# New step orders, a first chunk in plain float32 and ten staging places in a four-stage conditioned transformer kernel

### Which function is being tuned?

```python
# x (32, 128, 512), cond (32, 512), mask (32, 128); LN is layernorm without weights
shift, scale, gate = split(silu(cond) @ ada_w + ada_b, 3)
n = where(mask, LN(x) * (1 + scale) + shift, 0)
y = gelu(n @ ssm_w1 + ssm_b1) @ ssm_w2 + ssm_b2 + gelu(n @ bwd_w1 + bwd_b1) @ bwd_w2 + bwd_b2   # SSM, 2 x 512 wide
x = x + gate * where(mask, y, 0)
shift, scale, gate = split(silu(cond) @ ffada_w + ffada_b, 3)
n = LN(x) * (1 + scale) + shift
x = x + gate * (gelu_tanh(n @ ff_w1 + ff_b1) @ ff_w2 + ff_b2)          # FF, 1024 wide
shift, scale = split(cond @ wt_attn + bt_attn, 2)
n = (LN(x) * ln1_w + ln1_b) * (1 + scale) + shift
q, k, v = n @ wq + bq, n @ wk + bk, n @ wv + bv                        # 16 heads of 32
x = x + softmax(q @ k.T / sqrt(32)) @ v @ wo + bo                      # ATT
shift, scale = split(cond @ wt_ffn + bt_ffn, 2)
n = (LN(x) * ln2_w + ln2_b) * (1 + scale) + shift
x = x + gelu(n @ w1 + b1) @ w2 + b2                                    # FFN, 2048 wide
```

### What does the change do?

All five order strings are new. `STAGING` goes from 5 to 8, with 10 places early (`STAGING_PLACES` 7 to 10), and the ring of gelu outputs from 3 to 4 places. Chunk 0 (`PLAIN = 1`) is computed in plain float32 from the staged weight itself, 4 matmuls of 256 columns and one of 512 columns for each of two tiles, without a split of its weight, its tokens or its gelu output for this use. The splitting of weights 0 and 1 in two column halves (`SPLIT`) goes. The gate rows leave in one transfer instead of four and come back in another layout.

```diff
-STAGING = 5
+STAGING = 8
-H_RING = 3
+H_RING = 4
-SPLIT = 2
+PLAIN = 1
-EARLY_UNITS, STAGING_PLACES = 40, 7
+EARLY_UNITS, STAGING_PLACES = 40, 10
 PE_STEPS = """
-warm:0 warm:1 warm:2 warm:3 warm:4 warm:5 warm:6 warm:7 turn:0@0 quarter:0 warm:8 warm:9 warm:10 warm:11 quarter_turn:0 warm:12 warm:13 quarter:1
-warm:14 warm:15 warm:16 warm:17 quarter_turn:1 quarter:2 turn:1@1 warm:18 warm:19 quarter_turn:2 warm:20 quarter:3 warm:21 warm:22 warm:23 warm:24
-warm:25 warm:26 quarter_turn:3 m1_block:0@2 m1_block:1 m1_block:2 warm:27 warm:28 warm:29 warm:30 m1_block:3 m1_start:0 m1_start:1@3 m1:0 m1:1 m1:2@0
-warm:31 warm:32 warm:33 warm:34 m2_start:0 m1:3@1 m2:0 m2_start:1 m2:1 m2_start:2 m2:2 m2_start:3 m2:3 m1:4@2 m1:5@3 m1:6@0 turn:2@1 m2_start:4 m2:4
...
-kq:9@0 kq:10@2 kq:11@3 turn_probs:0 turn_probs:1 turn_probs:2 turn_probs:3 kq:12@1 scores:2 scores:3 weigh:0@0 kq:13@2 kq:14@3 kq:15@1 proj:0@0
-turn_probs:4 turn_probs:5 turn_probs:6 turn_probs:7 v:1@0 scores:4 scores:5 turn:12@2 weigh:1@3 v:2@1 v:3@0 turn_probs:8 proj:1@2 turn_probs:9
-turn_probs:10 turn_probs:11 weigh:2@3 scores:6 scores:7 turn:13@1 proj:2@0 m1_start:32@2 m1:32 m1:33@3 turn_probs:12 m1:34@1 m1:35@0 turn_probs:13
+warm:0 warm:1 warm:2 warm:3 warm:4 warm:5 warm:6 warm:7 warm:8 warm:9 warm:10 warm:11 warm:12 warm:13 warm:14 warm:15 warm:16 warm:17 warm:18
+quarter:0 turn:0@1 warm:19 quarter_turn:0 quarter:1 warm:20 warm:21 warm:22 warm:23 warm:24 warm:25 warm:26 quarter_turn:1 quarter:2 warm:27 warm:28
+turn:1@0 warm:29 warm:30 quarter_turn:2 warm:31 quarter:3 warm:32 warm:33 warm:34 warm:35 warm:36 warm:37 warm:38 quarter_turn:3 m1_block:0@2
+m1_block:1 m1_block:2 m1_block:3 warm:39 warm:40 warm:41 warm:42 warm:43 warm:44 warm:45 warm:46 m2_start:0 m1_start:1@0 m1:1 m2:0 m2_start:1 m1:2@3
+m2:1 m1:3@2 m2_start:2 m2:2 m1:4@1 m1:5@0 m2_start:3 m2:3 m2_start:4 m2:4 m2_start:5 m2:5 m1:6@2 m1:7@3 m2_start:6 turn:2@1 m2:6 turn:3@0 m2_start:7
...
+kq:7@0 turn:10@2 turn:11@3 scores:0 scores:1 v:0@0 kq:8@1 ada:16@2 kq:9@3 ada:17 kq:10@0 turn_probs:0 turn_probs:1 ada:18 ada:19 turn_probs:2
+turn_probs:3 kq:11@1 ada_turn:4@2 scores:2 scores:3 kq:12@3 weigh:0@2 kq:13@0 kq:14@1 kq:15@3 proj:0@2 turn_probs:4 turn_probs:5 turn_probs:6
+turn_probs:7 v:1@1 scores:4 scores:5 weigh:1@1 v:2@2 proj:1@0 turn_probs:8 turn_probs:9 turn:12@2 turn_probs:10 v:3@3 turn_probs:11 turn:13@0 scores:6
+scores:7 weigh:2@2 m1_start:32@3 m1:32 m1:33@1 proj:2@2 m1:34@0 turn_probs:12 turn_probs:13 turn_probs:14 m1:35@2 turn_probs:15 m1:36@3 m2_start:32
...
+        first_x, first_h = kq[:, 0, 0, :, :], kq[:, 0, 1, :, :]
...
             def first_block(k):
-                pe.wait_ge(first_hi_act, k + 1)
-                pe.wait_ge(first_hi_dve, k + 1)
+                pe.wait_ge(first_mod_act, k + 1)
+                pe.wait_ge(first_mod_dve, k + 1)
                 if k == 0:
-                    pe.wait_ge(*rounded(0, 0))
-                products(target[:, 0:HTOK], [(slot(0, HI)[:, k * P:(k + 1) * P], tokens(0, HI, k))], first=k == 0)
+                    pe.wait_ge(*loaded(STREAM_AT["w", 0]))
+                last = nc.tensor.matmul(target[:, 0:HTOK], staged(STREAM_AT["w", 0])[:, k * P:(k + 1) * P], first_x[:, k, :],
+                                        start=k == 0, stop=k == KC - 1)
...
+            def plain_second(g, tile):
+                return nc.tensor.matmul(wide[:, tile, :], first_h[:, g, tile * P:(tile + 1) * P], staged(STREAM_AT["w", g])[:, D:2 * D],
+                                        start=g == 0, stop=False)
...
             def store_gates(item):
                 sp.wait_ge(gates_copied, item + 1)
-                for part in range(GROUPS):
-                    sp.dma_start(gates_dram[item][:, part * P:(part + 1) * P],
-                                 gates[part * COND_COLS:part * COND_COLS + BPC, item, :]).then_inc(gates_stored[item], 16)
+                sp.dma_start(gates_dram[item], gates[:, item, :]).then_inc(gates_stored[item], 16)
...
+    nc = bass.Bass("TRN2", target_bir_lowering=False, dynamic_dma_scratch_size=1024)
```

More of the change, by code:

```diff
@@ L141 @@
[L141 to L144, removed]
@@ L153 @@
[L153 to L156, removed]
@@ new lines @@
+m2:1 m1:3@2 m2_start:2 m2:2 m1:4@1 m1:5@0 m2_start:3 m2:3 m2_start:4 m2:4 m2_start:5 m2:5 m1:6@2 m1:7@3 m2_start:6 turn:2@1 m2:6 turn:3@0 m2_start:7
+m2:7 gate:0@2 gate:1 ada:8@3 m1_start:8@1 m1:8 m1:9@2 m1:10@0 ada:9 m2_start:8 m2:8 ada:10 m2_start:9 m2:9 ada:11 m1:11@1 m2_start:10 m2:10 m1:12@2
+m1:13@3 m2_start:11 m2:11 m1:14@2 m2_start:12 m2:12 ada_turn:2@1 m2_start:13 m2:13 m1:15@0 turn:4@1 turn:5@3 m2_start:14 m2:14 gate:2@2 gate:3
+m2_start:15 m2:15 m1_start:16@0 m1:16 m1:17@3 m1:18@1 m2_start:16 m2:16 m2_start:17 m2:17 m1:19@2 m2_start:18 m2:18 m1:20@3 m1:21@1 m2_start:19 m2:19
@@ new lines @@
+m2_start:20 turn:6@3 m2:20 m1:22@1 turn:7@2 m1:23@0 m2_start:21 m2:21 m2_start:22 m2:22 m1_start:24@0 m1:24 m2_start:23 m2:23 m1:25@2 m1:26@0
+m2_start:24 m2:24 m2_start:25 m2:25 m1:27@2 ada:12@3 m1:28@1 ada:13 ada:14 ada:15 m2_start:26 m2:26 ada_turn:3@0 m1:29@2 m2_start:27 m2:27 turn:8@1
+m1:30@0 m2_start:28 m2:28 m1:31@3 turn:9@2 m2_start:29 m2:29 m2_start:30 m2:30 m2_start:31 m2:31 kq:0@1 kq:1@3 kq:2@2 kq:3@3 kq:4@2 kq:5@1 kq:6@2
+kq:7@0 turn:10@2 turn:11@3 scores:0 scores:1 v:0@0 kq:8@1 ada:16@2 kq:9@3 ada:17 kq:10@0 turn_probs:0 turn_probs:1 ada:18 ada:19 turn_probs:2
@@ new lines @@
+turn_probs:3 kq:11@1 ada_turn:4@2 scores:2 scores:3 kq:12@3 weigh:0@2 kq:13@0 kq:14@1 kq:15@3 proj:0@2 turn_probs:4 turn_probs:5 turn_probs:6
+turn_probs:7 v:1@1 scores:4 scores:5 weigh:1@1 v:2@2 proj:1@0 turn_probs:8 turn_probs:9 turn:12@2 turn_probs:10 v:3@3 turn_probs:11 turn:13@0 scores:6
+scores:7 weigh:2@2 m1_start:32@3 m1:32 m1:33@1 proj:2@2 m1:34@0 turn_probs:12 turn_probs:13 turn_probs:14 m1:35@2 turn_probs:15 m1:36@3 m2_start:32
+m2:32 weigh:3@0 m1:37@2 m2_start:33 m2:33 proj:3@1 m2_start:34 m2:34 m1:38@1 m2_start:35 m2:35 m2_start:36 m2:36 turn:14@0 m2_start:37 m2:37 turn:15@2
@@ L167 @@
[L167 to L170, removed]
+load_silu:0 silu:0 normalise:0 first_mod:0 normalise:1 load_gelu:0 first_mod:1 first_mod:2 first_hi:0 hi:0 first_mod:3 hi:1 gelu:0 first_hi:1 hi:2
@@ L193 @@
+bias:8 lo:18 bias:9 lo:19 lo:20 rstd:10 rstd:11 lo:21 lo:22 divide:0 bias:10 divide:1 bias:11 divide:2 divide:3 lo:23 lo:24 divide:4 divide:5 divide:6
+divide:7 rstd:12 lo:25 divide:8 divide:9 divide:10 rstd:13 divide:11 lo:26 lo:27 divide:12 divide:13 divide:14 divide:15 lo:28 lo:29 lo:30 rstd:14
+lo:31 bias:12 rstd:15 lo:32 bias:13 lo:33 lo:34 lo:35 lo:36 bias:14 lo:37 lo:38 lo:39 bias:15
 """
 SP_STEPS = """
-consts:0 x:0 unit:0 x:1 unit:1 unit:2 unit:3 unit:4 unit:5 unit:6 unit:7 x:2 x:3 unit:8 unit:9 late:0 unit:10 unit:11 unit:12 b2:0 unit:13 unit:14
@@ L196 @@
-unit:15 unit:16 unit:17 unit:18 unit:19 store:0 unit:20 spread:0 unit:21 unit:22 ffb:0 unit:23 unit:24 unit:25 unit:26 unit:27 unit:28 unit:29 unit:30
-rows:0 store:1 unit:31 unit:32 unit:33 unit:34 unit:35 unit:36 unit:37 spread:1 unit:38 unit:39 unit:40 unit:41 unit:42 unit:43 unit:44 unit:45
+consts:0 x:0 unit:0 x:1 unit:1 unit:2 unit:3 unit:4 unit:5 unit:6 unit:7 unit:8 x:2 unit:9 unit:10 x:3 unit:11 unit:12 unit:13 late:0 unit:14 unit:15
+unit:16 unit:17 unit:18 unit:19 b2:0 store:0 unit:20 unit:21 spread:0 unit:22 unit:23 unit:24 unit:25 unit:26 unit:27 ffb:0 unit:28 unit:29 unit:30
@@ L198 @@
+unit:31 unit:32 store:1 unit:33 spread:1 unit:34 unit:35 unit:36 unit:37 unit:38 unit:39 rows:0 unit:40 unit:41 unit:42 unit:43 unit:44 unit:45
 unit:46 unit:47 unit:48 unit:49 unit:50 unit:51 unit:52 unit:53 unit:54 unit:55 unit:56 unit:57 unit:58 unit:59 out:0 out:1 out:2 out:3 out:4
@@ L271, in cond_seq_kernel @@
         out_stored = sem("out_stored")
-        hi_done, hi_half = sem("hi_done"), [sem("hi_first"), sem("hi_second")]
-        lo_done = {step: (sem(step + "_pool"), sem(step + "_dve")) for step in ("lo", "lo_a", "lo_b")}
+        hi_done = sem("hi_done")
+        lo_done = sem("lo_pool"), sem("lo_dve")
         quarter_done, quarter_copied, quarter_turned, quarter_table = (
             sem("quarter_done"), sem("quarter_copied"), sem("quarter_turned"), sem("quarter_table"))
-        first_hi_act, first_hi_dve, first_mod_act, first_mod_dve = (
-            sem("first_hi_act"), sem("first_hi_dve"), sem("first_mod_act"), sem("first_mod_dve"))
+        first_high_done, first_mod_act, first_mod_dve = sem("first_high_done"), sem("first_mod_act"), sem("first_mod_dve")
         cond_done = sem("cond_done")
@@ L333, in loaded, with rounded, split_done @@
             return unit_loaded[PLACE_OF[q]], 16 * sum(PLACE_OF[i] == PLACE_OF[q] for i in range(q + 1))
-        def rounded(i, part):
-            return (hi_half[part], i + 1) if i < SPLIT else (hi_done, i - SPLIT + 1)
-        def split_done(i, part=1):
-            step = ("lo_a", "lo_b")[part] if i < SPLIT else "lo"
-            on_dve = (step, i) in DVE_ORDER
```

(143 more changed lines are left out.)

73 lines of the change are left out of this document (35 added, 38 removed).

### What does the profiler show before the change?

One profiled execution on the slowest core, in us unless ns is written; L12 is line 12 of the kernel. 1 busy time (PEld: TensorE's weight loads), 2 busy tenths in 40 slices (PEclk: granted clock), 3 DMA queues, 4 the chain that ended last, 5 costly groups with the idle time before them and its releaser, 6 DMA issues.

```text
span 292.3 us, 6342 instructions; the slowest of 8 cores (287.8 to 292.3 us)
## 1 busy us (share of the span) xinstructions
PE 278.6 (95%) x2073; PEld 241.9 (83%) x2073; DVE 127.7 (44%) x300; ACT 161.3 (55%) x392; POOL 128.3 (44%) x99
## 2 busy tenths in 40 slices
PE   2699999999999999999999999799999999999994
PEld 2469897798777979979999978698879999889983
DVE  1258934355538556178164355663551111211212
ACT  4247755346852635595698979695643274423240
POOL 0208660446835304499748684962260367200000
PEclk9999999999999999999999999999999999999999
DMA  6997593499999205047402240220040200000102
GB/s 159 327 322 234 186 327 137 146 281 313 350 352 323 117 9 210 0 156 252 169 2 61 85 130 18 74 72 3 2 145 3 72 0 2 0 0 3 72 2 72
DMA packets 11040, 37.91 MB, mean 130 GB/s; under 512 B 1248, under 2 KB 1792, under 8 KB 10752
## 3 DMA queue, kind: packets, MB, share of 16 engines
q1 hardware_dynamic: 11008, 37.50, 38.9%
HBM read 36.43 MB, written 1.06 MB: 128 GB/s over the span
## 4 chain that ended last, share of the span: by engine, by line
PE 91%; DVE 3%; issue 2%; DMA 2%; ACT 1%; DVEq 0%; POOL 0%; SPq 0%; ACTq 0%; POOLq 0%
PE banks L448 46%; PE wide L561 30%; PE banks L461 3%; PE banks L523 2%; PE wide L645 2%; PE wide L467 2%; DMA x_tiles<-x_dram 2%; PE banks L656 1%; PE wide L478 1%; PE wide L637 1%; DVE weights L828 1%; PE wide L489 1%; PE banks L510 1%; DVE bn L794 1%; ACT xhat L715 1%
## 5 line engine op out<-in xcount | busy, mean ns | idle before, releaser
L448 PE MATMUL banks<-xn,weights 128*128 128x256 f32 x960 | 123.3, 286 | 0.3 <-issue 0.2
L448 PEld LDWEIGHTS banks<-xn,weights 128*128 128x128 f32 x960 | 119.3, 192 | 4.6 <-issue 3.2
L1019 POOL TENSOR_TENSOR weights<-staging,weights 128x1024 fp32r<-128x1024 f32 (+1 forms) x33 | 76.5, 2337 | 56.1 <-ACT weights L708 48.7
L561 PE MATMUL wide<-weights,h 128*128 128x512 f32 x384 | 94.6, 395 | 0.4 <-DVE h L823 0.4
L561 PEld LDWEIGHTS wide<-weights,h 128*128 128x128 f32 x384 | 69.9, 188 | 16.1 <-issue 2.8
L741 ACT ACTIVATE h<-banks,consts 128x256 fp32r<-128x256 f32 x64 | 30.3, 473 | 69.5 <-PE banks L448 41.1
L823 DVE TENSOR_TENSOR h<-banks,h 128x256 fp32r<-128x256 f32 x64 | 26.7, 422 | 78.5 <-ACT banks L742 78.4
L708 ACT ACTIVATE weights<-staging 128x1024 fp32r<-128x1024 f32 x34 | 35.6, 1071 | 9.5 <-PE wide L561 5.9
L742 ACT ACTIVATE banks<-banks,consts 128x256 f32<-128x256 f32 x64 | 28.3, 442 | 0.0
L1039 POOL TENSOR_TENSOR probs<-probs,inv 128x512 f32<-128x512 f32 x16 | 16.5, 1040 | 16.0 <-DVE inv L983 16.0
L761 ACT ACTIVATE probs<-wide,negmax 128x128 f32<-128x128 f32 x64 | 22.4, 413 | 0.2 <-DVE negmax L973 0.2
(11 more groups left out here) (83 smaller groups left out, 235.4 us busy)
## 6 DMA issues: line engine op xcount, KB each, us to landing
staging<-stream_dram SPq DMA_DIRECT2D x50, 512.0 KB, 7.3
values<-stream_dram SPq DMA_DIRECT2D x10, 512.0 KB, 8.1
x_tiles<-x_dram SPq DMA_DIRECT2D x4, 256.0 KB, 6.9
probs<-gate_rows SPq DMA_DIRECT2D x1, 1024.0 KB, 7.6
probsT<-gate_rows SPq DMA_DIRECT2D x1, 1024.0 KB, 13.2
bias_rows<-rows_att_dram SPq DMA_DIRECT2D x1, 768.0 KB, 11.2
out_dram<-x_tiles SPq DMA_DIRECT2D x3, 256.0 KB, 2.1
bias_rows<-rows_ssm_dram SPq DMA_DIRECT2D x1, 512.0 KB, 6.5
```

Of the source, the lines that this page charges most:

```text
L448: done = nc.tensor.matmul(target, lhs, rhs, start=first and s == 0, stop=last and s == len(steps) - 1)
L561: return nc.tensor.matmul(wide[:, HALF_TILES * half + tile, :], h[:, g % H_RING, a, tile * P:(tile + 1) * P], slot(i, b)[:, D:2 * D], star ...
L1019: nc.gpsimd.tensor_tensor(slot(i, LO)[:, columns], staged(STREAM_AT["w", i])[:, columns], f32(slot(i, HI)[:, columns]), ALU.subtract).then ...
```

### What were the times without the change?

| | |
|---|---|
| time, median of 3 runs | 293.79 us (293.36 to 295.27) |
| the profiled execution | 293.93 us, its span 292.3 us; cores 287.8 to 292.3 us |
| busy share | PE 95%, PEld 83%, DVE 44%, ACT 55%, POOL 44% |
| TensorE idle for the first turn, until xhat | 4.3 us |
| TensorE idle for the constants | 3.3 us |
| first quarter's matmuls start | 10.64 us |
| DMA, 8 to 24 us | 323 to 328 GB/s |
| a group of 12 matmuls of a first product, full pace | 1.43 us |

### What did the forecast say?

The prediction took TensorE to bound the kernel and summed 293.8 - 4.5 (head) - 1.5 (attention holes) + 0.6 (plain chunk) = 288.4 us. It predicted 288.2 us, range 284.0 to 292.5.

### Faster or slower?

Run time went up by 2.7%.

The changed kernel took 301.96 us (median of 4 runs, 301.05 to 303.18) against 293.76 us before, a ratio of 1.027 (95% interval 1.022 to 1.032): slower by 8.2 us, outside the predicted range. Ratios here leave out executions in which the cores of a die ran some per cent longer at a lower granted clock. The profiled execution took 301.05 us; its slowest core, core 3, has a span of 299.5 us.

A forecast was written before the change was run, and what follows sets the result against it.

The forecast's parts named there:

- The ten staging places and the single gate transfer only keep the transfers ahead: Transfers throughout the kernel: these parts of the change only keep transfers ahead; no term in the sum.
- The rival named beforehand: First half and attention stage: filler and stream outrun roundings and transfers, won time returns as waits, new holes; about 295 us.
- The head: Before 32.66 us: longer filler without the 4.3 us hole, faster TensorE, stream begins 4 to 5 us earlier; 4.5 us saved.
- 5.4 were forecast: Whole kernel: the gain in the sum 293.8 - 4.5 - 1.5 + 0.6 = 288.4 us.
- The plain chunk: Chunk 0: 4 and 2 matmuls for 12 and 6, at four times the pace of one, cost about 0.6 us more.
- The attention holes: 183.50 to 185.35 and 186.46 to 188.05 us: 3.4 us of holes; chunk 32 and ada 16 to 19 save about 1.5 us.

### Why was the prediction wrong?

The main cause of the 8.2 us: the gate rows are read back from DRAM in pieces of 2 KB that lie 16 KB apart, which took 17.7 to 19.6 us where 8 KB in one piece took 7.3 to 8.5. With the old gate transfer put back, and all else of the change kept, the kernel took 291.8 us, 0.990 of the kernel before (0.987 to 0.993); with the new gate transfer alone in the kernel before it took 306.2 us, 1.040 (1.035 to 1.046).

- **The step that failed** is "The ten staging places and the single gate transfer only keep the transfers ahead". It put at nothing the new form of the gate transfer, which cost some 10 us (301.96 against 291.8). The diff shows what was needed to ask: the store writes all 128 rows of 512 bytes though 16 are used, and the spread takes four rows out of each 32. The rival named beforehand had a stream that runs ahead of the roundings and transfers, with new waits in the first half and in the attention stage, and about 295 us. A new wait did come in the first half, but from a transfer that had itself become slow, and 302 us came.
- **How 10 us of transfer became time.** Up to chunk 13 the median core was 5.1 us ahead of the kernel before. On the slowest core VectorE then waited 10.2 us for the gate rows, in the step that multiplies the first tile of the SSM output by them. Behind that step in its fixed order stood the split of a gelu output, so TensorE stood for 9.0 us. Then came the clock: on core 3 the granted clock was 0.66 from 68 to 74 us and 0.77 from 74 to 80, after TensorE had been idle, and 12 matmuls took 2.90 us instead of 1.43. That is the lower of the two levels, 1.2 GHz, at the end of the wait and for some 3 us of the work after it: about 1.5 us more lost. Between the gelus of chunks 13 and 16 the median core went from 5.1 us ahead to 4.0 us behind; that stretch took 22.8 us, and 13.4 us with the old gate transfer put back.
- **The head, the work ahead of the steady stream of chunks, was right in size and in mechanism.** Predicted were 4.5 us, from a first quarter 2 us earlier and an engine that comes up to speed there. Measured, on the median core, were chunk 1's gelu 4.2 us earlier (on core 3 the first quarter began at 7.77 us, right behind the longer filler, instead of 10.64 on the slowest core before) and chunk 13's 5.1 us earlier. The 8 matmuls of a quarter took 1.08 us in all four quarters on six of the eight cores before; in the changed kernel they took 0.64 us from the second quarter on, on seven of eight. But the head depends on when the first weights come. Stretches of core 2, and below it of core 7, in the run with the old gate transfer put back (busy us by engine, PEclk, DMA share, GB/s):

```profile
12.00:16.00 4.00, 3.42 (x36) 2.35 (x36) 2.16 (x9) 2.96 (x5) 0.00 (x0) 1.00 1.00 315
16.00:20.00 4.00, 3.96 (x27) 3.21 (x25) 2.68 (x7) 3.82 (x7) 0.00 (x0) 1.00 1.03 319
```

```profile
12.00:16.00 4.00, 2.91 (x21) 1.87 (x20) 0.95 (x4) 2.57 (x4) 0.00 (x0) 0.64 0.85 292
16.00:20.00 4.00, 4.00 (x24) 2.97 (x23) 1.82 (x6) 1.54 (x3) 0.00 (x0) 0.50 1.04 344
```

  On core 7 TensorE waited 2.9 us in three pieces for the first weight units, and the clock it had gained fell back to the lower level, from 13.1 to 23.4 us. This agrees with the Trainium skill, TensorE: Matmul & The Clock Gate, The HAM clock gate, which has the throttled state as the default, released by activity. Cores 0, 1 and 7 of that run, with a mean clock of 0.982 to 0.988, ended at 288.6 to 289.9 us, the others, at 0.997 to 1.000, at 284.2 to 286.9. The time counts the slowest core. Over the executions that the ratio counts, the median core ended at 291.3 us before and at 285.95 us with the old gate transfer put back, 5.35 us earlier where 5.4 were forecast. The slowest core ended only 2.5 us earlier, and in seven of the eight executions it was one with a clock under 0.99. So the cores whose clock fell in the head hold back what the run gains (2.8 us, 294.2 times 0.0096).
- **The plain chunk was too cheap in the sum.** The paces that the prediction used elsewhere, 0.12 and 0.24 us a matmul, give at four times the pace 3.8 us for its 4 and 2 matmuls against 2.9 us for 12 and 6: 1.0 us more, not 0.6, so the sum had a slip. Measured were 1.93 us for the 4 and 0.94 and 1.0 us for the 2, together 3.9 us against 1.43 + 1.39 us: 1.1 us more.
- **The attention holes were misread, and nothing was won there.** The prediction took 3.4 us of holes from the chain of waits and hoped for 1.5 us. The chain left TensorE for that time, but a chain follows what released the next step; TensorE was at queued work for part of it and idle for only 1.00 and 0.51 us. In their place the slowest core of the changed kernel has waits of 0.6 us for turned probabilities and 0.6 us for a weight, besides two of 0.2 us. From the gelu of chunk 16 to its last matmul the median core took 207.3 us in the kernel before, in the changed kernel and with the old gate transfer put back alike: all that the change wins, it wins ahead of that point. There the median core of the run with the old gate transfer was 5.7 us ahead, so about the 5.4 us of the forecast came on that core, but from the first part alone. Which of the new orders and places made its lead grow from 4.1 us at chunk 1 to 5.7 us at chunk 16 was not tested.

What makes the distance slow is open. Shown is that the kernel took 294.6 us with the pieces 2.5 KB apart and 302 to 304 us, in four forms, with the pieces 16 KB apart. Shown too is what does not help: a quarter of the readers on each address, from four copies (303.7 us), one piece at a time (303.0 us), or four small stores in place of the large one (302.2 us). Four packets of 2 KB in place of one of 8 KB, out of rows in one piece, took 294.0 us against 291.8, so the packets' size is about 2 us of it. That the far pieces collide in one part of the memory is a guess. The Trainium skill, DMA: Bandwidth & Descriptors, Latency and other measured facts, reports something alike for copies whose rows lie at a pitch of a large power of two, from 2 MiB up, and that padding by a few KiB restored the rate; it calls the collision of lock-stepped streams an inference. No run here has that pitch; what these traces show is a slow read at 16 KB, with every partition reading the same pieces, so whether it is the same thing is not shown. Not tried was another distance, such as 18.5 KB, which would tell whether it is the distance or its being a power of two. One core alone wasn't run either, so whether the eight cores, which all do this at about the same time, are part of it stays open.

### What carries over to other kernels?

A small transfer that a fixed order of steps waits for deserves its own line in the sum, however few bytes it has: here the one that hands over four rows of 2 KB to all partitions cost some 10 us. When several partitions read the same rows back from DRAM, store them so that what is read lies in one piece; saving three transfer issues of about 0.3 us each is no gain if the layout that allows it scatters the rows. And count as a hole only the idle time of the engine itself: time in which the chain of waits leaves an engine can still be busy time of that engine.

### What the hardware did that was not expected

- Broadcast reads of 2 KB packets took 17.7 us from issue to landing with pieces 16 KB apart, at 77 GB/s and a busy share of 0.78 of the transfer engines; with pieces 2.5 KB apart 7.9 to 13.7 us, and out of 8 KB in one piece with 8 KB packets, in the same step orders, 7.0 to 10.1 us, by both such reads of all cores. The time also differs from one place in the kernel to another: the second such read took 9.7 to 13.2 us in the kernel before, out of one piece, and 12.5 to 17.9 us in the changed kernel, out of far pieces.
- Transfers issued behind such a one suffer with it: with the new gate transfer in the kernel before, a weight unit issued 1.0 us after it landed 20.2 us after its issue, for a TensorE wait of 10.8 us.
- A wait of 9.0 us cost about 1.5 us on top, as TensorE's granted clock had fallen to the lower level and came back only some 3 us after work had resumed; with the old gate transfer put back the clock also fell in the head, on the three of eight cores whose longest wait for a first weight unit was 1.1 to 1.2 us; on the other five that wait was at most 0.9 us. That the waits are the cause is not shown.
